# At most four scatters of token numbers in flight

## The edit

The scatters get four semaphores in turn in place of one. From the fifth on, GpSimd waits ahead of each scatter until the one four back has landed. SyncE waits for all four semaphores ahead of reading the list back.

```diff
+NSCAT = 4
...
-        d_sc, d_il, g_row = sem("d_sc"), sem("d_il"), sem("g_row")
+        d_sc = [sem(f"d_sc{i}") for i in range(NSCAT)]
+        d_il, g_row = sem("d_il"), sem("g_row")
...
-                e.wait_ge(d_sc, 16 * NB)
+                for i in range(NSCAT):
+                    e.wait_ge(d_sc[i], 16 * (NB // NSCAT))
                 e.dma_start(il[:], il_h.ap().rearrange("(p b) w -> p (b w)",
                                                        p=128)
                             ).then_inc(d_il, 16)
...
                 for t in range(NB):
+                    if t >= NSCAT:
+                        e.wait_ge(d_sc[t % NSCAT], 16 * (t // NSCAT))
                     e.indirect_dma_start(
                         il_h.ap(), bass.IndirectOffsetOnAxis(
                             ap=sli[:, t:t + 1], axis=0),
                         tokid[:, 2 * t:2 * t + 2], None,
                         bounds_check=slot_end, oob_is_err=False
-                        ).then_inc(d_sc, 16)
+                        ).then_inc(d_sc[t % NSCAT], 16)
                 for u in range(IC, 20):
                     load_sh(e, u)
```

## What the kernel has to compute

```python
h = _layernorm(x) * (1 + ca) + sa
x = x + ga * _L0_attn_ref(h, W_K, W_Q, W_V, W_O)      # x: 8 x 2048 x 1024, 16 heads, causal
h = _layernorm(x) * (1 + cb) + sb
# the feed-forward part, of h as rows of 1024
logits = x @ gate_w                                   # 8 experts
top_id = argmax(logits); score = sigmoid(max(logits))
y = silu(x*score @ rt_gate[e]) * (x*score @ rt_up[e]) @ rt_down[e]   # e = top_id, inner size 2048
shared = silu(x @ sh_gate) * (x @ sh_up) @ sh_down
x = x + gb * (shared + y)
```

## Where the time went without the edit

| what | value |
|---|---|
| time, median of 3 | 1524.74 us (1519.26 to 1527.62) |
| profiled execution, its time | 1525.38 us |
| span of its slowest core (core 6) | 1523.8 us |
| spans of all cores | 1502.1 to 1523.8 us |
| TensorE busy | 1369.0 us (90%) |
| VectorE, ScalarE, GpSimd busy | 586.2, 538.9, 389.3 us |
| GpSimd's own DMA queue | 43088 packets, 155.25 MB, 56.8% of 16 engines |
| 16 scatters, issue of one on GpSimd | 0.97 us (median) |
| pause of TensorE from about 641 to 656.66 us | 15.65 us |
| the chain of waits, share of ring loads | 1% |

### Its profile

The page is one execution under the profiler, slowest core; times in us unless marked ns, Lnnn a source line. Parts: engine busy times, 40 slices in busy tenths (PEclk is TensorE's granted clock), DMA queues, the critical chain, the costliest instruction groups (busy, mean ns, idle before and its releaser), DMA issues.

```text
span 1523.8 us, 23741 instructions; the slowest of 8 cores (1502.1 to 1523.8 us)
## 1 busy us (share of the span) xinstructions
PE 1369.0 (90%) x8001; PEld 718.1 (47%) x8080; DVE 586.2 (38%) x974; ACT 538.9 (35%) x799; POOL 389.3 (26%) x540
## 2 busy tenths in 40 slices
PE   3298999999999789579979999999999999999996
PEld 2144333333332234234547548657557566576453
DVE  6555465567433368213212223232232232232222
ACT  0365678887777936210211111202201112111010
POOL 2254121212121236630212121230221121211131
PEclk9999999999999999789999999999999999999998
DMA  9999233443252399897878968977988988879683
GB/s 273 241 143 134 57 94 116 125 111 111 42 80 60 70 227 312 159 155 161 156 144 171 152 159 169 167 163 161 165 173 170 184 156 162 183 159 159 146 290 112
DMA packets 67426, 235.08 MB, mean 154 GB/s; under 512 B 12000, under 2 KB 12016, under 8 KB 66928
## 3 DMA queue, kind: packets, MB, share of 16 engines
q0 software_dynamic: 43088, 155.25, 56.8%
q1 hardware_dynamic: 19616, 65.73, 13.0%
q10 hardware_dynamic: 4608, 12.58, 2.6%
HBM read 327.88 MB, written 46.19 MB: 245 GB/s over the span
## 4 chain that ended last, share of the span: by engine, by line
PE 76%; DMA 10%; issue 4%; ACT 4%; DVE 3%; POOL 1%; another core or an unknown queue 1%; SPq 0%; ACTq 0%; DVEq 0%; POOLq 0%
PE S L698 34%; PE z L745 9%; PE ut L745 8%; PE ut L506 7%; PE S L565 5%; PE z L589 5%; PE S L524 3%; PE z L594 3%; DMA wf<-wmod 3%; ACT PT L884 3%; DMA xw<-x 2%; DMA y<-XR,il_s 1%; DMA ring<-wrt 1%; DMA wqk<-wqk 1%
## 5 line engine op out<-in xcount | busy, mean ns | idle before, releaser
L698 PE MATMUL S<-XgT,ring 128*128 128x384 bf16 x2048 | 335.9, 327 | 5.6 <-DVE act L1225 3.2
L930 ACT ACTIVATE sil<-S 128x384 f32<-128x384 f32 (+2 forms) x240 | 108.8, 455 | 642.1 <-PE S L698 610.2
L1225 DVE TENSOR_TENSOR act<-sil,S 128x384 bf16<-128x384 f32 (+2 forms) x240 | 121.9, 510 | 433.7 <-PE S L698 400.6
L698 PEld LDWEIGHTS S<-XgT,ring 128*128 128x128 bf16 x2048 | 200.8, 98 | 139.0 <-issue 8.2
L698 PE MATMUL S<-Hb,shw 128*128 128x256 bf16 (+1 forms) x1792 | 228.3, 290 | 18.3 <-DVE act L1225 18.3
L884 ACT ACTIVATE PT<-S 128x1024 bf16<-128x1024 f32 x224 | 212.4, 1030 | 41.2 <-PE S L565 40.7
L698 PEld LDWEIGHTS S<-Hb,shw 128*128 128x128 bf16 x1792 | 175.1, 98 | 71.4 <-issue 24.6
L315 POOL DMA_DIRECT2D ring<-wrt x168 | 89.8, 537 | 395.7 <-PE S L698 340.9
L1340 POOL TENSOR_SCALAR_AFFINE_SELECT PT<-PT 128x256 bf16<-128x256 bf16 x128 | 70.0, 556 | 254.5 <-ACT PT L884 204.0
L565 PE MATMUL S<-Qb,Kb 64*128 64x512 bf16 (+3 forms) x640 | 114.6, 352 | 14.7 <-ACT PT L884 12.1
L506 PE MATMUL ut<-Hb,wqk 128*128 128x512 bf16 x489 | 116.6, 379 | 3.9 <-ACT PT L884 1.5
(11 more groups left out here) (111 smaller groups left out, 1281.6 us busy)
## 6 DMA issues: line engine op xcount, KB each, us to landing
ring<-wrt POOLq DMA_DIRECT2D x168, 512.0 KB, 11.8
wm<-wmod SPq DMA_DIRECT2D x32, 512.0 KB, 4.6
wbf<-wrt POOLq DMA_DIRECT2D x24, 512.0 KB, 10.7
shw<-wsh POOLq DMA_DIRECT2D x24, 512.0 KB, 13.0
ring<-wbf POOLq DMA_DIRECT2D x24, 512.0 KB, 6.0
wf<-wmod SPq DMA_DIRECT2D x16, 512.0 KB, 12.0
xt<-x ACTq DMA_DIRECT2D x16, 512.0 KB, 24.5
xw<-x SPq DMA_DIRECT2D x16, 512.0 KB, 6.3
```

The lines of the kernel that those rows point to most:

```text
L698: mm = e.matmul(out, w[:, m * 1024 + dc * 128: m * 1024 + (dc + 1) * 128], rhs, start=(dc == 0), stop=(dc == DC - 1), skip_group_check=True)
L930: e.activation(sil[q % 2][:, 0:n], S2[q % 2][:, 0:n], AF.Silu).then_inc(a_sl, 1)
L1225: e.tensor_mul(act[:, a0 + ic * n:a0 + (ic + 1) * n], sil[q % 2][:, 0:n], S2[q % 2][:, 512:512 + n]).then_inc(v_act, 1)
```

## Measured

The kernel needs nearly the same time, 0.31% more.

The kernel took 1526.52 us (median) against 1524.13 us for the kernel before. The ratio is 1.0031 with a 95% interval from 1.0015 to 1.0046: slower by 0.3%, some 4.7 us of 1522.

The account below looks back on a forecast made before the run. The prediction took DMA to bound the stretch between router and first expert: work behind the scatters moves 20 to 30 us, later DMA idle of 14.6 us gives some back, leaving 5 to 15, taken as 8: 1533 us, range 1517 to 1549.

Parts of the forecast that it names:

- slower by over 0.5%: Outcome for the whole kernel's time against the kernel before: slower by more than 0.5%, chance 0.45.
- within 0.5%: Outcome for the whole kernel's time against the kernel before: a difference of at most 0.5%, chance 0.35.
- What bounds this stretch is DMA, not GpSimd: Between router and first expert: DMA engines are full until the ring is; TensorE is busy 4.13 of 10 us from 780.
- The fifth is issued at about 654: GpSimd's fifth scatter: issued only at about 654 us instead of 634, as scatters land at about 652 to 657.
- The other twelve go in three rounds of four, the last leaves at 669 to 680, and everything behind moves 20 to 30 us: GpSimd's scatters: each round takes 5.1 to about 8.9 us; last leaves at 669 to 680, not 648; later work moves 20 to 30.
- DMA is idle later, 14.6 us, and gives some back: From 710 to 740 us, with the ring full, DMA shares of 0.44, 0.31 and 0.79 leave 14.6 us to recover delay.
- its 5 to 15: Delay in us expected to reach the end of the first expert's loads, after later DMA idle gives some back; 8 taken.
- It could end faster if bursts free TensorE's pause: TensorE's pause of some 15 us at 641: short scatter bursts might free it, giving about 1512 us; faster by over 0.5%, chance 0.2.

## Afterwards

### Why the prediction held, and which of its steps did not

The prediction was 1533 us, 8 us slower, and gave its largest chance to slower by over 0.5%. Measured was slower by 0.31% (0.15% to 0.46%), some 4.7 us, which is the case "within 0.5%" that had been given 0.35. The direction and the range held, and the size was too large by some 3 us. Part of that nearness is luck, as the steps show.

**Main cause, as measured.** GpSimd waits 16.9 us (core 6) ahead of the fifth scatter until the first has landed behind eight weight loads, and the shared-weight loads behind it in the same instruction stream leave 16.5 us later. The DMA engines run dry meanwhile: they are idle for 18.6 us in the 75 us behind the router, against 2.5. It is these held-back loads that cost, not the limit and not the late list. With GpSimd held until the eight loads had landed, but no limit on the scatters, the kernel took 1.012 of the time before (1.0062 to 1.0178). With one scatter in flight in place of four, 28.0 us more of idle DMA put the first expert 28.8 us later, and the kernel took 1.0213. With four shared-weight loads moved ahead of the scatters, and no limit, the ring loads left 12.8 us later than before, DMA was idle for only 5.6 us, and the time was that of before (0.9986, 0.9966 to 1.0005). Whether the cost is idle DMA as such or only the late shared weights is not parted by a run. The traces point to the weights: with one in flight TensorE waited 27.3 us for them, nearly all of the delay, and with the change its wait for ring loads did not grow.

**"What bounds this stretch is DMA, not GpSimd": half shown.** It was not GpSimd before the change: with four loads moved ahead of the scatters the ring loads left 12.8 us later at no cost. But DMA was not the only limit. From the router's end to the first expert's first result store, TensorE was busy for 155.2 of 172.6 us on cores 0 to 3 before and waited for ring loads for only 4.7 us.

**"The fifth is issued at about 654": near, by luck in part.** It was 650.72, after a wait of 16.9 us. The estimate took the shortest landing of 8.9 us and the median of 22.1 as those of scatters. They are not: on that core no scatter's landing is recorded, 8.9 us is the read-back of the list and 22.1 the mean of that and of its first filling (35.4 us). On a core where the landings are recorded (core 2) the first scatter took 21.8 us and the last 7.4, so numbers of other operations fell near the right ones. The fifth also waits for the first landing only, where the estimate went by the 652 to 657 at which all should have landed.

**"The other twelve go in three rounds of four, the last leaves at 669 to 680, and everything behind moves 20 to 30 us": wrong, and the step that failed.** There are no rounds. With the queue empty a scatter lands in 2.1 to 2.6 us (medians on cores 0 to 3), so at one each 1.28 us four are not in flight for long enough to hold the next. GpSimd waited once, the last scatter left at 664.76, and the shared-weight loads moved by 16.5 us, the ring loads by 9.1. The 8.9 us that were taken as the upper bound of a round are the read-back of the list, and even a scatter's own landing before, 7.4 us and more, was time in a queue. In the Trainium skill, the page "DMA: Bandwidth & Descriptors", section "Anatomy of one DMA — SWDGE (gpsimd) path", gives a fixed cost of about 2.0 us for a DMA issued by GpSimd. An estimate from that figure puts the landing of a small scatter in an empty queue at about 2 us, and the trace agrees with 2.1.

**"DMA is idle later, 14.6 us, and gives some back": right in kind, mis-sized.** The room from 710 to 740 was used (shares of 1.02, 1.03 and 0.99 on core 6 after the change), though in part it opened again behind it (0.56 from 740 to 750). Of 16.1 us more idle (18.6 less 2.5) 5.0 us reached the first expert on cores 0 to 3: TensorE waited 3.0 us for shared weights where it had not before, and was busy some 3 us longer for the same matmuls, at a mean granted clock of 0.93 in place of 0.94, while its other waits were 1.0 us shorter. With the hold as measured, 16.5 us and for the ring loads 9.1, less 14.6 the prediction's own sum would have given 2 us or nothing in place of its 5 to 15; that its hold was too long helped to bring it near. The bytes show one more reason. By 80 us behind the router 12.7 MB had been moved in place of 14.1 (means of all cores), which at some 170 GB/s (the windows from 740 to 780 before have 162 to 177 on core 6) is 8 us and not 16. Before, too, the engines moved little around the landing of the sixteen scatters (core 2; the last two columns are DMA share and GB/s):

```profile
640.00:645.00 5.00, 5.00 (x24) 2.25 (x23) 1.27 (x2) 0.60 (x1) 3.89 (x4) 1.00 1.01 203
645.00:650.00 5.00, 5.00 (x25) 2.27 (x24) 0.69 (x1) 1.19 (x2) 4.26 (x6) 1.00 0.97 138
650.00:655.00 5.00, 5.00 (x25) 2.29 (x24) 1.38 (x2) 0.60 (x1) 3.00 (x6) 1.00 0.54 25
655.00:660.00 5.00, 5.00 (x25) 2.29 (x24) 0.69 (x1) 1.19 (x2) 0.00 (x0) 1.00 1.15 101
```

With the change the scatters land while nothing else is there to slow. That this is the half that never was lost is read from the two traces, and no run isolates it. By 150 us 0.8 MB, 5 us, were still missing on cores 0 to 3.

**"It could end faster if bursts free TensorE's pause": the mechanism showed, and was too small to win.** On cores 4 to 7 the pause fell from 14.4 to 17.1 us down to 2.0 to 7.0, by 11.1 us in the mean. But the first expert was through only 2.3 us sooner on them, because a later wait came in its place, 8.0 us in the mean: VectorE, and TensorE behind it, stood for a load of rows of the result that took some 14 us in the now full DMA engines. Counted from the router these cores ended 4.4 us sooner in the profiled executions (888.7 and 893.1) and cores 0 to 3 1.7 us later. This is one execution of each, and within the kernel before the stretch from the router to the end differs by 17 us between cores. The 0.3% of the result comes from many executions. How much of the cost the shorter pause pays back on average was not isolated.

### What to carry to other kernels

Here the wait that caps the transfers in flight cost through what stands behind it on the issuing engine, not through what it caps. Before adding one, ask what is ahead in the same queue (here eight loads, for which GpSimd waited 16.9 us) and whether the engine has other loads to issue that keep DMA busy meanwhile. Late work can be free as long as the transfers that the compute engines need next go on: with four shared-weight loads ahead of the scatters the ring loads left 12.8 us later at no cost. (A limit of four together with loads to cover its wait was not tried.) A landing time read from a full queue is no latency: the median of the scatters was 14.1 us with the weight loads ahead of them and 2.1 us with the queue empty (core 2 of both). And before such a number is used, see of which operations it is: a minimum of 8.9 us over all operations on the list was its read-back, and no scatter was in it.

### What the runs showed that was not expected

- Around the landing of sixteen scatters of 128 rows each, tiny in bytes, between weight loads of the same queue, the rate falls from 203 GB/s to between 25 and 138 for some 20 us (windows of 5 us from 645 to 665 on core 2 before). They land from 650 to 655; what keeps the rate at 101 and 95 for the 10 us behind that is not isolated.
- TensorE, ScalarE and VectorE pause together in the stretch of the scatters, though by the profile every input of the next operation was computed: 14.4 to 17.1 us before, on cores 4 to 7 alone; 7.8 to 16.6 us with GpSimd held ahead of the first scatter and 7.4 to 10.1 us with four loads moved ahead of the scatters, on cores 0 to 3 alone; 2.0 to 7.0 us with four in flight on cores 4 to 7, at most 2.7 with eight in flight, on two of cores 0 to 3; none with one. In each profiled execution that had it, it struck cores of one die alone (cores 0 to 3 are one, 4 to 7 the other). The kernels with a limit on scatters have the short ones or none. What holds the engines stays open: the backlog in the queue does not set the length (with four loads moved ahead of the scatters the backlog was longer and the pause shorter), and no releaser is in the records.
